# Attention heads on their own 32 rows of the array instead of keys set apart by zeros, in a fused kernel on eight cores

## The chip, the cores and the metric

The kernel runs on the 8 cores of one Trainium2 chip. Each core does the same program on its own batch element of 256 tokens by 128 features; no data passes between cores. The metric is the device time of the slowest core in microseconds, as the median of several runs.

## The reference, cut to what matters

Per batch element there are four stages, each adding its result to the residual: a Mamba-like layer, a mixture of experts, a latent attention, and the same mixture of experts again. The change touches only the attention: 16 heads of 8 features over 256 tokens, with RMS-normalised queries and keys, a causal mask and a softmax. All arithmetic is float32. In outline, with x the normalised tokens of one batch element:

```python
q, k, v = x @ Wq.T, x @ Wk.T, x @ Wv.T          # heads of HD = 8, H = 16; the kernel folds the small products into one table
q, k = rms_norm(q, q_norm_w), rms_norm(k, k_norm_w)   # with a second key part added
s = einsum('thd,shd->hts', q, k) * HD**-0.5
s = where(causal, s, -inf)
p = exp(s - max(s, axis=-1)); p = p / sum(p, axis=-1)
o = einsum('hts,shd->thd', p, v)                # added to x
```

## The kernel before, in words

Heads are taken in four groups of four (NG = 4, HG = 4). Head j of a group sits in partitions 32 j to 32 j + 31 of a transposed tile (SLOT = 32): four times 8 values, namely high and low parts of the query or key, rounded so that products of rounded float32 (F32R) give float32 accuracy together, and a last slot that carries the negated maximum of the row, again as high and low part, against ones on the keys' side. Tokens come in two tiles of 128 (C = 2, P = 128, T = 256). DEC = 384 stands for the three 128x128 blocks that a causal 256x256 matrix has: (0,0), (0,1), (1,1).

Each engine has its own instruction list, and semaphores (wait_ge, then_inc) join them. TensorE's list in attention (attn_pe, L945 to L1132) is written out by hand, at L1084 to L1120. It does, per group:

- turn_pad (L963): two transposes into a PSUM bank, of padded queries or keys. turned_keys (L614 on ScalarE, L1420 on VectorE) and keys_apart (L433 on GpSimd, from k_t) copy each head's 32 partitions into k_z, a tile of 4096 columns that is otherwise zeros (memset at L416), so that a matmul over 64 or 128 rows sees one head's keys only.
- first_mask and first_maxima (L971, L991): the causal mask by a bfloat16 matmul with the identity, then scores of the first token tile of all four heads by one matmul of 128 rows and 512 columns (L1006); second_mask and second_maxima (L979, L1009): the second tile by four matmuls of 64 rows (L1015), two heads in each of two banks.
- VectorE: two reductions, over 512 and 1024 elements (L1438, L1441), then the maxima as high and low part into q_pad (L1446, L1449).
- queries_less_max (L1019): the queries again, now with the maxima, through bank 3, copied by ScalarE (L627; group 3 by VectorE, L1452).
- scores (L1027): transposed scores by four 64-row matmuls (L1040) and four of 128 rows (L1050); group 3 gets its mask by matmuls (L1044, L1053), groups 0 to 2 by GpSimd's hide_future (L444), after ScalarE's exponentials (L671, L676).
- values (L1057): 16 issued matmuls onto 32 columns of the array each (L1069); ScalarE copies the result (L632), for group 2 VectorE (L1454). Then the results are transposed (L1130), divided by their sums and added.

keep_clock (L691) issues matmuls on a tile of zeros whose results nobody reads.

Of the kernel before, what the change touches and what calls it, by code (L numbers as in the profile page):

```python
# [30 lines left out]
def hybrid_kernel(nc, x, front_w, mamba_w, moe_w, latent_w, low_w, w_o_t, out):  # L31
# [15 lines left out]
    SLOT = 32  # L47
    DEC = T + P
# [5 lines left out]
    with ExitStack() as ctx:  # L54
# [17 lines left out]
        mask_ts = sb("mask_ts", [P, 4, P], BF16)  # L72
        mask_st = sb("mask_st", [P, 4, P], BF16)
# [106 lines left out]
        k_z = sb("k_z", [P, NG, HG, T], F32R, stack=attn)  # L180
        k_t = sb("k_t", [P, NG, T], stack=attn)
        neg_max = sb("neg_max", [P, NG, C, HG], stack=attn)
# [44 lines left out]
        s_qt = sem("s_qt"); s_kz_a = sem("s_kz_a"); s_klo_d = sem("s_klo_d"); s_kz_d = sem("s_kz_d"); s_kt1 = sem("s_kt1"); s_kt = sem("s_kt"); s_kz_p = sem("s_kz_p")  # L227
        s_seen = sem("s_seen"); s_m_ps = sem("s_m_ps"); s_max = sem("s_max")
        s_nm = sem("s_nm"); s_q2_ps = sem("s_q2_ps"); s_q2 = sem("s_q2"); s_e_ps = sem("s_e_ps"); s_exp = sem("s_exp")
# [11 lines left out]
        def m_banks(g):  # L241
            return (0, 6) if g == 0 else (4, 2)

        def e_banks(g):
            return (0, 6) if g < NG - 1 else (4, 2)


        def o_bank(g):
            return 7 if g < NG - 1 else 3
# [91 lines left out]
        def _(pool):  # L341
# [26 lines left out]
            def masks():  # L368
# [4 lines left out]
                pool.affine_select(out=mask_ts[:, :, :], in_=mask_ts[:, :, :], compare_op=ALU.is_ge, fill=MASKED,  # L373
                                   base=0, pattern=[[0, 4], [-1, P]], channel_multiplier=1).then_inc(s_const, 1)
                pool.affine_select(out=mask_st[:, :, :], in_=mask_st[:, :, :], compare_op=ALU.is_ge, fill=MASKED,
                                   base=0, pattern=[[0, 4], [1, P]], channel_multiplier=-1).then_inc(s_const, 1)
# [35 lines left out]
            def attention_pads():  # L412

                pool.wait_ge(m_xt_ps, C)
                pool.wait_ge(s_w_lo, 2 * (1 + NE))
                pool.memset(k_z[:, :, :, :].bitcast(F32), 0.0).then_inc(s_pads, 1)  # L416
                for pad in (q_pad, k_pad, v_pad):
                    pool.memset(pad[:, :, :, :], 0.0).then_inc(s_pads, 1)
                pool.wait_ge(s_pads, 4)
                pool.memset(k_pad[:, :, :, 3 * HD:3 * HD + 2], 1.0).then_inc(s_pads, 1)  # L420
                pool.memset(v_pad[:, :, :, HD:HD + 1], 1.0).then_inc(s_pads, 1)
# [11 lines left out]
            def keys_apart(g, heads_):  # L433

                for j in heads_:
                    lanes = slice(SLOT * j, SLOT * (j + 1))
                    pool.tensor_copy(k_z[lanes, g, j, :], k_t[lanes, g, :]).then_inc(s_kz_p, 1)

            def hide_future(g):

                pairs = [[0, HG], [1, P]]
                for c, at_ in enumerate((0, T)):
                    pool.wait_ge(s_exp, 2 * g + c + 1)
                    pool.affine_select(out=probs[:, g % 3, :, at_:at_ + P], in_=probs[:, g % 3, :, at_:at_ + P],  # L444
                                       compare_op=ALU.is_ge, fill=0.0, base=0, pattern=pairs,
# [13 lines left out]
            pool.wait_ge(s_pads, 6)  # L459
# [4 lines left out]
            pool.wait_ge(s_kt1, 1)  # L464
# [5 lines left out]
            pool.wait_ge(s_kz_p, 8)  # L470
            for g in range(NG - 1):
                hide_future(g)

        @block.scalar
        def _(act):
# [105 lines left out]
            def attn_act():  # L581
# [32 lines left out]
                def turned_keys(g):  # L614
                    act.wait_ge(s_kt_ps, 1)
                    for j in range(HG // 2):
                        lanes = slice(SLOT * j, SLOT * (j + 1))
                        act.copy(k_z[lanes, g, j, :], PS[lanes, 4, g * T:(g + 1) * T]).then_inc(s_kz_a, 1)

                def turned_queries(g):  # L620
                    act.wait_ge(s_qt_ps, 1)
                    act.copy(q_t[:, 0, g, :], PS[:, 7, g * T:(g + 1) * T]).then_inc(s_qt, 1)

                def queries_out(g):

                    act.wait_ge(s_q2_ps, g + 1)
                    act.copy(q_t[:, 1, g, :], PS[:, 3, 0:T]).then_inc(s_q2, 1)  # L627

                def values_out(g):

                    act.wait_ge(s_pv, g + 1)
                    act.copy(o_t[:, g, :], PS[:, o_bank(g), 0:T]).then_inc(s_ot, 1)  # L632
# [5 lines left out]
                act.wait_ge(s_pads, 6)  # L638
# [7 lines left out]
                turned_keys(1)  # L646
                key_high(1)
                query_high(1)
                value_columns(1)
                act.wait_ge(s_kz_d, 2)  # L650
                act.copy(k_t[P // 2:P, 1, :], PS[P // 2:P, 4, T:2 * T]).then_inc(s_kt1, 1)
                turned_queries(1)
                act.wait_ge(s_kt_ps, 2)
                act.copy(k_t[:, 2:NG, :], PS[:, 5, :].rearrange("p (g t) -> p g t", g=2)).then_inc(s_kt, 1)
                act.wait_ge(s_qt_ps, 2)
                act.copy(q_t[:, 0, 2:NG, :], PS[:, 3, :].rearrange("p (g t) -> p g t", g=2)).then_inc(s_qt, 1)
                act.wait_ge(s_kt, 1)
                for j in range(HG // 2):
                    lanes = slice(SLOT * j, SLOT * (j + 1))
                    act.copy(k_z[lanes, 2, j, :], k_t[lanes, 2, :]).then_inc(s_kz_a, 1)  # L660
                queries_out(0)

                for g in range(NG):
                    if g >= 2:
                        values_out(g - 2)
# [865 lines left out]
```

## Time and profile before

| | |
|---|---|
| median of 3 runs | 117.44 us (117.04 to 117.69) |
| the profiled execution | 117.61 us |
| its span, slowest core | 115.9 us (other cores 113.6 to 115.4) |
| attention within the span | about 59 to 85.6 us |
| busy on that core: TensorE, ScalarE, VectorE, GpSimd | 105.1, 79.9, 79.3, 46.2 us |
| granted TensorE clock | 1.000 on all cores |

The profile is that of one execution on the slowest core. A line of the list view gives the busy time and the mean of one instruction in ns; a line of a timeline gives the start, the length, the engine, the source line and how many instructions are merged. TensorE's weight loads (PEld) are listed apart from its matmuls (PE); an fp32 matmul is recorded as two passes, a rounded one as one. Recorded matmul lengths hold the pipeline's own delay, so that the distance of starts, not the length, tells what a matmul occupies.

### The profile page before, as it was taken

How to read it: one execution, taken by the hardware profiler on the slowest of the kernel's cores; microseconds unless marked ns; L12 is line 12 of the kernel's file. 1: busy time of each engine (PE TensorE's matmuls, PEld its weight loads, DVE VectorE, ACT ScalarE, POOL GpSimd, SP SyncE). 2: the span in 40 equal slices, each digit the busy share in tenths (PEclk: the TensorE clock that was granted, in tenths of full speed). 3: DMA queues.
4: the chain of work that ended last, by engine and by line, in shares of the span. 5: the costliest groups of instructions: out<-in, count | busy, mean ns of one | idle time of the engine just before them, and what ended most of it. 6: DMA issues, size and time to landing. Idle time of an engine off the chain costs nothing.

```text
span 115.9 us, 2333 instructions; the slowest of 8 cores (113.6 to 115.9 us)
## 1 busy us (share of the span) xinstructions
PE 105.1 (91%) x817; PEld 88.3 (76%) x817; DVE 79.3 (68%) x225; ACT 79.9 (69%) x178; POOL 46.2 (40%) x70
## 2 busy tenths in 40 slices
PE   0279989999999999999999879999989999999991
PEld 0148868977799999999853546666649999999991
DVE  2537069978468646999765689871673895897781
ACT  2540677586879999999435895777177897777720
POOL 6269208999302888999200176444000000000000
DMA  2988006786173055000000000000000007500001
GB/s 49 142 229 313 8 0 191 229 270 221 31 209 127 9 158 204 0 3 6 0 0 0 0 3 0 6 0 0 6 0 0 0 3 156 214 0 0 0 0 45
DMA packets 2939, 8.20 MB, mean 71 GB/s; under 512 B 592, under 2 KB 1008, under 8 KB 2928
## 3 DMA queue, kind: packets, MB, share of 16 engines
q1 hardware_dynamic: 2624, 7.80, 22.3%
q10 hardware_dynamic: 304, 0.27, 1.3%
q8 instruction: 6, 0.10, 0.3%
q14 instruction: 5, 0.04, 0.1%
HBM read 7.91 MB, written 0.15 MB: 70 GB/s over the span
## 4 chain that ended last, share of the span: by engine, by line
PE 77%; DVE 8%; ACT 5%; DMA 5%; issue 2%; DVEq 1%; ACTq 1%; POOL 0%
PE PS L862 8%; PE PS L896 8%; PE PS L867 7%; PE PS L897 7%; PE PS L898 7%; PE PS L863 7%; DMA front_s<-front_w 5%; PE PS L712 3%; PE PS L965 3%; PE PS L1069 3%; PE PS L1050 2%; PE PS L1040 2%; PE PS L732 1%; PE PS L1015 1%; PE PS L694 1%
## 5 line engine op out<-in xcount | busy, mean ns | idle before, releaser
L1300 DVE TENSOR_TENSOR h_lo<-PS,h_hi 128x512 fp32r<-128x512 f32 x34 | 23.2, 686 | 9.9 <-ACT PS L563 9.5
L345 POOL TENSOR_TENSOR w_lo<-raw,w_hi 128x512 fp32r<-128x512 f32 x18 | 22.8, 1294 | 13.5 <-ACT w_hi L490 13.5
L562 ACT ACTIVATE h_hi<-PS 128x512 fp32r<-128x512 f32 (+1 forms) x38 | 22.4, 590 | 4.6 <-PE PS L867 4.6
L563 ACT ACTIVATE PS<-PS 128x512 f32<-128x512 f32 x34 | 20.9, 615 | 0.0
L862 PE MATMUL PS<-XH,w_hi 128*128 128x256 f32 x72 | 20.4, 285 | 0.5 <-DVE XH L1292 0.4
L896 PE MATMUL PS<-h_hi,w_hi 128*128 128x256 f32 x72 | 20.4, 283 | 0.0
L867 PE MATMUL PS<-XL,w_hi 128*128 128x256 f32 x72 | 20.3, 281 | 0.0
L897 PE MATMUL PS<-h_hi,w_lo 128*128 128x256 f32 x72 | 20.2, 280 | 0.0
L898 PE MATMUL PS<-h_lo,w_hi 128*128 128x256 f32 x72 | 20.1, 280 | 0.0
L863 PE MATMUL PS<-XH,w_lo 128*128 128x256 f32 x72 | 20.0, 279 | 0.0
L862 PEld LDWEIGHTS PS<-XH,w_hi 128*128 128x128 f32 x72 | 13.5, 188 | 0.8 <-DVE XH L1292 0.8
L896 PEld LDWEIGHTS PS<-h_hi,w_hi 128*128 128x128 f32 x72 | 13.5, 188 | 0.2
L897 PEld LDWEIGHTS PS<-h_hi,w_lo 128*128 128x128 f32 x72 | 13.6, 188 | 0.0
L867 PEld LDWEIGHTS PS<-XL,w_hi 128*128 128x128 f32 x72 | 13.6, 188 | 0.0
L898 PEld LDWEIGHTS PS<-h_lo,w_hi 128*128 128x128 f32 x72 | 13.5, 188 | 0.0
L863 PEld LDWEIGHTS PS<-XH,w_lo 128*128 128x128 f32 x72 | 13.5, 188 | 0.0
L490 ACT CAST w_hi<-raw 128x512 fp32r<-128x512 f32 x18 | 10.9, 626 | 1.6 <-DMA raw<-moe_w 1.5
L694 PE MATMUL PS<-still 128*128 128x512 bf16 x38 | 9.2, 380 | 0.0
L1350 DVE TENSOR_TENSOR gy<-gates_b,PS 128x256 f32<-128x256 f32 x14 | 5.8, 413 | 0.8 <-PE PS L898 0.8
L694 PEld LDWEIGHTS PS<-still 128*128 128x128 bf16 x38 | 3.6, 98 | 3.5 <-issue 0.2
L1355 DVE TENSOR_TENSOR acc<-acc,gy 128x256 f32<-128x256 f32 x14 | 6.0, 427 | 0.1
L700 PE MATMUL PS<-ident,xn 128*128 128x128 f32 x2 | 0.8, 462 | 5.2 <-DVE xn L1150 5.2
(230 smaller groups left out, 203.3 us busy)
## 6 DMA issues: line engine op xcount, KB each, us to landing
raw<-moe_w SPq DMA_DIRECT2D x9, 512.0 KB, 4.8
gates_b<-gates_d SPq DMA_DIRECT2D x2, 768.0 KB, 5.4
mamba_s<-mamba_w SPq DMA_DIRECT2D x1, 662.0 KB, 6.3
gates_b<-gates_d SPq DMA_DIRECT2D x2, 256.0 KB, 3.8
front_s<-front_w SPq DMA_DIRECT2D x1, 131.0 KB, 3.7
front_s<-front_w ACTq DMA_DIRECT2D x1, 131.0 KB, 5.3
X<-x SPq DMA_DIRECT2D x1, 64.0 KB, 2.2
X<-x ACTq DMA_DIRECT2D x1, 64.0 KB, 2.9
```

The costliest lines, as they stand in the source:

```text
L345: pool.tensor_tensor(w_lo[:, k, part, :], raw[:, k, part, :], w_hi[:, k, part, :].bitcast(F32), ALU.subtract).then_inc(s_w_lo, 1)
L490: act.copy(w_hi[:, k, part, :], raw[:, k, part, :]).then_inc(s_hi_a, 1)
L562: act.activation(h_hi[:, n % RING, cols], PS[:, n % RING, cols], ACT.Silu)
L563: act.activation(whole(n, cols), PS[:, n % RING, cols], ACT.Silu).then_inc(m_hi[m], 1)
L694: pe.matmul(PS[:, bank, :], still[:, 0:P], still[:, :], start=True, stop=True)
L862: pe.matmul(o, hi, XH[:, :], start=True, stop=False)
L863: pe.matmul(o, lo, XH[:, :], start=False, stop=False)
L867: return pe.matmul(o, hi, XL[:, :], start=False, stop=True)
L896: pe.matmul(o, hi, a_hi, start=h == 0 and i == 0, stop=False)
L897: pe.matmul(o, lo, a_hi, start=False, stop=False)
L898: mm = pe.matmul(o, hi, a_lo, start=False, stop=h == 1 and i == 1)
L1300: dve.tensor_tensor(h_lo[:, n % RING, cols], whole(n, cols), h_hi[:, n % RING, cols].bitcast(F32), ALU.subtract).then_inc(m_lo[m], 1)
```

## The change

Tiles and banks: k_z goes; k_t becomes F32R and is used directly. Every matmul of maxima and scores takes one head's 32 partitions (strip(j)). Each head has a PSUM bank with its three blocks side by side (384 columns). Maxima are made for two heads at a time, banks 0 and 1 or 6 and 7; scores in 12 units of one or two heads (E_UNITS), three a group. values writes to banks 0, 1, 6 and 7. VectorE's two small operations on the maxima move to GpSimd (maxima_apart), which handles hide_future by head. VectorE copies the results of groups 0 to 2, ScalarE that of group 3. keep_clock(2, 5) before the first maxima is dropped, and TensorE's list is written anew.

```diff
-        k_z = sb("k_z", [P, NG, HG, T], F32R, stack=attn)
-        k_t = sb("k_t", [P, NG, T], stack=attn)
+        k_t = sb("k_t", [P, NG, T], F32R, stack=attn)
+        M_BANKS = ((0, 1), (6, 7))
+        E_UNITS = (((0, 1), (3, 4)), ((2,), (5,)), ((3,), (3,)),
+                   ((0, 1), (4, 5)), ((2,), (3,)), ((3,), (4,)),
+                   ((2,), (5,)), ((3,), (3,)), ((0, 1), (4, 5)),
+                   ((2,), (3,)), ((0, 1), (4, 5)), ((3,), (3,)))
+        NU = len(E_UNITS) // NG
+        O_BANKS = (0, 1, 6, 7)
...
+            def maxima_apart(g):
+                maxima = neg_max[:, g, :, :].rearrange("p j c -> p c j")
+                nm_hi, nm_lo = (q_pad[:, C * g:C * (g + 1), :, 3 * HD + a] for a in range(2))
+                pool.wait_ge(s_max, 4 * (g + 1))
+                pool.tensor_copy(nm_hi.bitcast(F32R), maxima).then_inc(s_nm, 1)
+                pool.wait_ge(s_nm, 2 * g + 1)
+                pool.tensor_tensor(nm_lo.bitcast(F32R), maxima, nm_hi, ALU.subtract).then_inc(s_nm, 1)
+
+            def hide_future(u):
+                g, heads_ = u // NU, E_UNITS[u][0]
+                pool.wait_ge(s_exp, u + 1)
                 for j in heads_:
+                    seen = causal(probs[:, g % 3, j, :])
+                    pool.affine_select(out=seen, in_=seen, compare_op=ALU.is_ge, fill=0.0, base=0, pattern=[[0, C], [1, P]],
...
-            keys_apart(1, (2, 3))
-            pool.wait_ge(s_kt, 1)
-            keys_apart(2, (2, 3))
-            keys_apart(3, range(HG))
+            maxima_apart(0)
+            maxima_apart(1)
+            hide_future(0)
+            hide_future(1)
+            maxima_apart(2)
+            hide_future(2)
+            hide_future(3)
+            maxima_apart(3)
+            for u in range(4, NU * (NG - 1)):
+                hide_future(u)
...
+                def weights(u):
+                    g, (heads_, banks) = u // NU, E_UNITS[u]
+                    act.wait_ge(s_e_ps, u + 1)
+                    act.activation(probs[:, g % 3, heads_[0]:heads_[-1] + 1, :],
+                                   PS[:, banks[0]:banks[-1] + 1, 0:DEC],
+                                   ACT.Exp).then_inc(s_exp, 1)
...
                 for g in range(NG):
                     if g >= 3:
                         act.wait_ge(s_pv, g - 2)
+                    weights(NU * g)
+                    weights(NU * g + 1)
                     if g + 1 < NG - 1:
                         queries_out(g + 1)
+                    weights(NU * g + 2)
+                act.wait_ge(s_pv, NG)
+                act.copy(o_t[:, NG - 1, :], PS[:, O_BANKS[NG - 1], 0:T]).then_inc(s_ot, 1)
...
+                def maxima(g, pair):
+                    if g >= 1:
+                        pe.wait_ge(s_max, 4 * (g - 1) + 2 * (pair + 1))
+                    elif pair == 0:
+                        pe.wait_ge(s_v, 1)
+                    if g == 0 and pair == 1:
+                        pe.wait_ge(s_kt, 2)
+                        pe.wait_ge(s_qt, 2)
+                    heads_ = (2 * pair, 2 * pair + 1)
+                    banks = M_BANKS[pair]
+                    for b in banks:
+                        pe.matmul(PS[:, b, 0:DEC], ident_b[:, :], mask_ts[:, :, :].rearrange("p k t -> p (k t)"), start=True, stop=False)
+                    pe.wait_ge(s_kt, min(g, 2) + 1)
                     pe.wait_ge(s_qt, min(g, 2) + 1)
+                    for j, b in zip(heads_, banks):
+                        pe.matmul(PS[:, b, 0:P], q_t[strip(j), 0, g, 0:P], k_t[strip(j), g, 0:P], start=False, stop=False)
+                    for j, b in zip(heads_, banks):
+                        mm = pe.matmul(PS[:, b, P:DEC], q_t[strip(j), 0, g, P:T], k_t[strip(j), g, :], start=False, stop=True)
                     mm.then_inc(s_m_ps, 1)
...
+                    if u >= 2:
+                        pe.wait_ge(s_exp, u - 1)
...
+                    masked = g == NG - 1
+                    for j, b in zip(heads_, banks):
+                        pe.matmul(PS[:, b, 0:T], k_t[strip(j), g, 0:P], q_t[strip(j), 1, g, :], start=True, stop=False)
+                    for j, b in zip(heads_, banks):
+                        mm = pe.matmul(PS[:, b, T:DEC], k_t[strip(j), g, P:T], q_t[strip(j), 1, g, P:T], start=False,
+                                       stop=not masked)
+                    if masked:
+                        for b in banks:
+                            mm = pe.matmul(causal(PS[:, b, 0:DEC]), ident_b[:, :], mask_st[:, :, :], start=False, stop=True)
+                    mm.then_inc(s_e_ps, 1)
+
+                def values(g):
+                    pe.wait_ge(s_max, 4 * NG - 2 if g < 2 else 4 * NG)
+                    if g < NG - 1:
+                        pe.wait_ge(s_seen, HG * (g + 1))
                     else:
+                        pe.wait_ge(s_exp, NU * NG)
...
+                maxima(0, 0)
+                maxima(0, 1)
+                maxima(1, 0)
...
+                maxima(1, 1)
                 queries_less_max(0)
+                maxima(2, 0)
                 scores(0)
+                scores(1)
+                maxima(2, 1)
                 queries_less_max(1)
+                scores(2)
+                maxima(3, 0)
+                scores(3)
+                maxima(3, 1)
+                scores(4)
                 queries_less_max(2)
+                scores(5)
                 values(0)
+                scores(6)
+                scores(7)
+                queries_less_max(3)
+                scores(8)
+                values(1)
+                scores(9)
+                scores(10)
+                values(2)
+                scores(11)
+                values(3)
...
+                def greatest(g, pair):
+                    dve.wait_ge(s_m_ps, 2 * g + pair + 1)
+                    scored = PS[:, M_BANKS[pair][0]:M_BANKS[pair][1] + 1, 0:DEC]
+                    heads_ = slice(2 * pair, 2 * pair + 2)
+                    dve.tensor_reduce(neg_max[:, g, heads_, 0], scored[:, :, 0:P], AX.X, ALU.max, negate=True).then_inc(s_max, 1)
+                    dve.tensor_reduce(neg_max[:, g, heads_, 1], scored[:, :, P:DEC], AX.X, ALU.max, negate=True).then_inc(s_max, 1)
```

## Rows read from the trace of the kernel before

**Rows 1.** The page's busy times: us, share of the span, instructions of each engine.

```profile
PE 105.1 (91%) x817; PEld 88.3 (76%) x817; DVE 79.3 (68%) x225; ACT 79.9 (69%) x178; POOL 46.2 (40%) x70
```

**Rows 2.** Chain that ended last, by time, in attention: start, us, what.

```profile
64.86 0.42 DVE k_z L1424
...
66.36 0.30 DVE k L1413
...
66.68 0.41 ACT k_pad L603
...
67.67 1.13 PE PS L965 x8
```

**Rows 3.** Busy time by stretch: stretch, length, engines, PEclk, DMA share, GB/s.

```profile
30.00:58.00 28.00, 27.88 (x234) 27.30 (x234) 20.87 (x60) 24.93 (x51) 17.73 (x17) 1.00 0.24 77
69.10:75.90 6.80, 6.72 (x49) 4.21 (x53) 5.66 (x10) 4.32 (x8) 4.18 (x9) 1.00 0.01 2
75.90:81.60 5.70, 5.70 (x86) 3.60 (x85) 2.43 (x5) 4.59 (x8) 1.95 (x4) 1.00 0.00 0
```

**Rows 4.** Timeline of the weight loads, 64 to 83 us: start, length, engine, line.

```profile
74.72 0.12 PEld L989 LDWEIGHTS PS<-mask_ts,ident_b 128*128 128x128 bf16 x2
75.05 0.30 PEld L1015 LDWEIGHTS PS<-k_z,q_t 64*128 64x128 f32 x4 [0.21 <-issue]
75.48 0.20 PEld L965 LDWEIGHTS PS<-ident,q_pad 128*128 128x128 f32 x2
75.85 0.59 PEld L1069 LDWEIGHTS PS<-probs,v_pad 128*32 128x32 f32 x16 [0.17 <-issue]
76.63 0.30 PEld L1040 LDWEIGHTS PS<-q_t,k_z 64*128 64x128 f32 x4 [0.20 <-issue]
...
78.76 0.30 PEld L1040 LDWEIGHTS PS<-q_t,k_z 64*128 64x128 f32 x4 [0.20 <-DVE q_t L1452]
...
80.15 0.81 PEld L1069 LDWEIGHTS PS<-probs,v_pad 128*32 128x32 f32 x24 [0.23 <-issue]
...
81.61 0.86 PEld L1130 LDWEIGHTS PS<-ident,o_t 128*128 128x128 f32 x8 [0.20 <-issue]
```

**Rows 5.** Timeline of the matmuls, 59 to 67 us.

```profile
60.05 1.15 PE L958 MATMUL PS<-w_all,xa_t 32*128 32x160 f32 x16
61.13 2.55 PE L694 MATMUL PS<-still 128*128 128x512 bf16 x11
...
65.17 0.38 PE L976 MATMUL PS<-mask_ts,ident_b 128*128 128x512 bf16 x1
65.39 0.38 PE L989 MATMUL PS<-mask_ts,ident_b 128*128 128x256 bf16 x2
...
66.15 0.47 PE L1006 MATMUL PS<-k_z,q_t 128*128 128x512 f32 x1
```

**Rows 6.** Timeline of ScalarE: two instructions behind each other.

```profile
73.30 0.37 ACT L627 CAST q_t<-PS 128x256 fp32r<-128x256 f32 x1 [0.60 <-PE PS L965]
73.57 0.60 ACT L676 ACTIVATE probs<-PS 128x512 f32<-128x512 f32 x1
```

**Rows 7.** Groups of instructions by shape, 59 to 86 us: busy, mean ns, idle before.

```profile
L1441 DVE TENSOR_REDUCE neg_max<-PS 128x4 f32<-128x1024 f32 x4 | 4.9, 1222 | 0.4 <-PE PS L1015 0.3
...
L444 POOL TENSOR_SCALAR_AFFINE_SELECT probs<-probs 128x512 f32<-128x512 f32 x6 | 3.8, 635 | 3.9 <-ACT probs L671 2.3 <-ACT probs L676 1.7
...
L1438 DVE TENSOR_REDUCE neg_max<-PS 128x4 f32<-128x512 f32 x4 | 2.7, 686 | 0.6 <-PE PS L1006 0.6
...
L676 ACT ACTIVATE probs<-PS 128x512 f32<-128x512 f32 x4 | 2.4, 597 | 0.0
...
L627 ACT CAST q_t<-PS 128x256 fp32r<-128x256 f32 x3 | 1.1, 372 | 1.8 <-PE PS L965 1.8
```

**Rows 8.** Groups of GpSimd over the whole span: small operations.

```profile
L364 POOL TENSOR_TENSOR head_in<-head_of 128x8 f32<-128x8 f32 x1 | 0.2, 203 | 0.1
...
L372 POOL CAST iota<-iota_i 128x8 f32<-128x8 int32 x1 | 0.2, 189 | 0.1
```

More of the change, by code:

```diff
@@ L945, in attn_pe @@
             def attn_pe():
-                halves = [slice(P // 2 * i, P // 2 * (i + 1)) for i in range(2)]
                 keep_clock(8, 0)
@@ L956, in attn_pe @@
                         for i in (2 * half, 2 * half + 1):
[L957 to L959 removed]
+                            mm = pe.matmul(PS[:, i, c * 2 * P:c * 2 * P + (NSEC + 1) * HG * HD], xa_t[strip(i), rows(c)],
+                                           w_all[strip(i), :, :, :].rearrange("p s j e -> p (s j e)"), start=True, stop=True)
                     mm.then_inc(s_qkvm_ps, 1)
@@ L967, in turn_pad @@
                     return mm
-                def first_mask(g):
-                    narrow = m_banks(g)[1]
-                    if g >= 2:
-                        pe.wait_ge(s_max, 2 * g - 1)
-                    pe.matmul(PS[:, narrow, :].rearrange("p (j t) -> p j t", j=HG), ident_b[:, :], mask_ts[:, :, :],
-                              start=True, stop=False)
-                def second_mask(g):
-                    wide = m_banks(g)[0]
-                    if g == 1:
-                        pe.wait_ge(s_kt, 1)
-                    if g >= 2:
-                        pe.wait_ge(s_max, 2 * g)
-                    for b in range(2):
-                        both = PS[:, wide + b, :].rearrange("p (j t) -> p j t", j=2)
-                        pe.matmul(both[:, :, P:T], ident_b[:, :], mask_ts[:, 0:2, :], start=True, stop=False)
@@ L1009, in second_maxima @@
-                def second_maxima(g):
-                    wide = m_banks(g)[0]
-                    for c in range(C):
-                        for b in range(2):
-                            both = PS[:, wide + b, :].rearrange("p (j t) -> p j t", j=2)
-                            mm = pe.matmul(both[:, :, rows(c)], q_t[halves[b], 0, g, P:T],
-                                           k_z[halves[b], g, 2 * b:2 * b + 2, rows(c)], start=False, stop=c == C - 1)
+                def maxima(g, pair):
[11 more added lines that the diff above has]
+                    pe.wait_ge(s_kt, min(g, 2) + 1)
+                    pe.wait_ge(s_qt, min(g, 2) + 1)
+                    for j, b in zip(heads_, banks):
+                        pe.matmul(PS[:, b, 0:P], q_t[strip(j), 0, g, 0:P], k_t[strip(j), g, 0:P], start=False, stop=False)
+                    for j, b in zip(heads_, banks):
+                        mm = pe.matmul(PS[:, b, P:DEC], q_t[strip(j), 0, g, P:T], k_t[strip(j), g, :], start=False, stop=True)
@@ L1093, in attn_pe @@
-                turn_keys(1)
-                pe.wait_ge(s_v, 2)
-                turn_queries(1)
-                first_mask(1)
-                first_maxima(1)
-                second_mask(1)
-                second_maxima(1)
+                pe.wait_ge(s_klo_d, 1)
+                for g in range(2):
+                    turn_pad(k_pad, (4, 7)[g], 0, g).then_inc(s_kt_ps, 1)
+                pe.wait_ge(s_qlo, 1)
+                for g in range(2):
+                    turn_pad(q_pad, (5, 6)[g], 0, g).then_inc(s_qt_ps, 1)
@@ L1101, in attn_pe @@
+                maxima(0, 0)
+                maxima(0, 1)
+                maxima(1, 0)
+                pe.wait_ge(s_klo, 1)
+                for g in range(2, NG):
+                    mm = turn_pad(k_pad, 5, (g - 2) * T, g)
+                mm.then_inc(s_kt_ps, 1)
+                pe.wait_ge(s_qlo, 2)
+                for g in range(2, NG):
+                    mm = turn_pad(q_pad, 4, (g - 2) * T, g)
+                mm.then_inc(s_qt_ps, 1)
+                maxima(1, 1)
                 queries_less_max(0)
-                first_mask(2)
```

220 lines of the change are left out of this document (51 added, 169 removed).

## Prediction, made before the changed kernel was run

> **What bounds the kernel now.** I read the page's busy shares first, then the busy time by stretch, then the chain of work that ended last in order of time, then TensorE's weight loads over attention, because their starts show what one block of matmuls costs. TensorE is the busiest engine with 105.1 of 115.9 us [rows 1]; the MoE stages on either side are untouched, so only attention, 64.2 to 81.6 us, counts. Its chain has two parts. Until 67.67 it goes from engine to engine: transposed keys, DVE's copies into k_z, DVE's second half of the keys, ACT's rounding, TensorE again [rows 2]. From there to 81.6 it stays on TensorE, which is busy 6.72 of 6.80 us and then 5.70 of 5.70; DVE has 5.66 and then 2.43 in those stretches [rows 3]. So after 69 us a DVE or ACT step saved is worth nothing unless TensorE's own list gets shorter, and that list is what I price.
>
> **What a block costs.** "Rows" of the array change between 128 (transposes, masks), 64 (L1015, L1040) and 128x32 (L1069). The starts of the weight loads [rows 4] give whole blocks, refilling included: two masks of 256 columns and the change to 64 rows, 74.72 to 75.05, 0.33 us; four 64-row matmuls as two waves of two, and back, 75.05 to 75.48, 0.43; two transposes and a change, 75.48 to 75.85, 0.37; values of one group, 75.85 to 76.63, 0.78. Two masks without a change take 0.22 (512 columns of mask take 65.17 to 65.39 [rows 5]), so a change costs about 0.10. Within a 0.43 block 0.11 is the first weight load, 0.11 each of the two waves, 0.10 the change back.
>
> **The new PE list by part.** Masks for two heads are now 2 x 384 columns: 0.33 plus a change 0.10 = 0.43. The strips behind them are again two waves (128 columns, then 256; the second waits for its weights), 0.43. So maxima of a head pair cost 0.86, eight times. Alone, a scores unit (256, then 128 columns) is 0.43 less 0.05 = 0.37, one head or two alike; directly behind strips it adds only its streams, 0.17. That 32-row strips run two at a time like 64-row halves is seen at L958: 16 passes of 160 columns from 60.05 to 61.13 [rows 5]; at 2 cycles a column, 0.133 us each, one after the other they would need 2.1.
>
> **The start.** Without k_z (copies by DVE and ACT, 32 partitions each) the keys and queries of groups 0 and 1 are four 0.37 us ACT copies [rows 7]; ACT starts the next 0.27 after a copy's start (73.30 to 73.57 [rows 6]). Before, four transposed key tiles were there at 64.83, just ahead of 64.86 [rows 2]; the first two are there 0.22 sooner, 64.61, and group 0's queries 0.5 after them, 65.11 (a transpose each 0.11, which runs on undisturbed); copies 64.65 to 65.02 and 65.15 to 65.52; masks stream from 65.17 as before [rows 5] to 65.49 (the two still matmuls of keep_clock are gone); strips start 65.59 where L1006 started at 66.15 [rows 5]. DVE, free of L1424, ends its second k at 65.33 and not 66.66 [rows 2], but ACT gets to key_high(1) only behind those four copies, at 65.96 (before 66.68). POOL's key_low(1) ends 66.86. The memset of k_z and POOL's eight copies go at no gain: the memset ran in the MoE stage, after which POOL stood waiting for ACT's query_high, and the copies ran beside TensorE's busy list.
>
> **To values(0).** From 65.17: eight maxima 6.85; scores 0 and 1 behind maxima (2,0) 0.28, scores 3 and 4 0.17 each, scores 2 and 5 alone 0.37 each, 1.36; eight transposes of groups 2 and 3, 0.93; q2 of groups 0 to 2 1.01. Waits: 0.09 for the second query copy (66.06), 0.21 for DVE's first two reductions. Sum 10.4, so values(0) starts at 75.6; before 75.85. The reductions hide: DVE's 0.686 for 512 elements and 1.222 for 1024 [rows 7] make 0.42 for 256, and with some 0.07 of overlap between neighbours (an estimate) 0.95 a pair, 7.6 for all eight, within 9.7 us of list. The last end at 75.8, and that they are early brings nothing, since TensorE's list has q2(3) only behind values(0) and scores 6 and 7.
>
> **The rounding on POOL.** Nearest rows are 0.19 for an 8-wide copy and 0.20 for an 8-wide subtraction [rows 8]; with 0.05 at each wait 0.5 us from maximum to nm. Queued behind its waits for s_max are hide_future units. nm is ready at 68.6, 71.5, 73.7 and 76.3, its transposes' turn comes at 69.8, 72.1, 74.9 and 76.9: free, with 0.5 us spare at the tightest; without that cover 0.5 once for the last group. hide_future over 256 elements lies between 0.19 and 0.635 [rows 7, 8]; I take 0.40 (linear). Values(2) needs the two of unit 8, ready at 79.5, its turn is 79.8; at 0.635 each it starts 0.2 late.
>
> **From values(0) on.** Before: 75.85 to the transposes of the results, 81.61 [rows 4], 5.76. After: values(0) 0.78; scores 6 and 7 0.49; q2(3) 0.37; a wait of 0.16 for the exponentials of unit 6; scores 8 0.37; values(1) 0.78; scores 9 with a mask 0.59; scores 10 with two masks 0.69; values(2) 0.78; scores 11 with a mask to its end 0.49; then a new wait: its results land 0.17 later, the exponentials of 384 elements take 0.49 (between 0.372 for 256 and 0.597 for 512 [rows 7]; on the path here, so +-0.1), with semaphores 0.75 in all; values(3) 0.78. Sum 7.03. Group 3's scores cost 1.83 in three units with three changes of mode where one block of 1.39 (78.76 to 80.15 [rows 4]) did, and values(3) could begin on the first half of the heads before; now it waits for unit 12 of 12, and nothing is left to put in front of it. A pair's exponentials, 768 elements, I take as 0.81, between 0.597 and twice that; ACT is never late elsewhere. The results' DVE copies and their banks 0, 1, 6, 7 hold nobody up: the maxima are long read.
>
> **Sum.** 75.6 + 7.03 = 82.6 against 81.61: 1.0 us later (start and maxima -0.25, tail +1.27). All that follows shifts with it. The profiled execution took 117.61 (span 115.9 and 1.7 around it), so 118.6 for the same; it stands 0.17 above the median of 117.44, so 118.45 as a median.
>
> **A rule weighed.** The window over the MoE shows 234 full-array matmuls with as many weight loads in 28 us, 0.12 a pair for 256 columns [rows 3]: loads run beside matmuls of the same rows. The Trainium skill ("TensorE: Matmul & The Clock Gate", "Part 3: Packing small matmuls — row/col tiling") says that weight loads overlap matmuls in flight only where the row group differs. By that rule the seven waves of scores 0, 1, 3 and 4 that follow on the same strips would cost up to 0.1 more each.
>
> **Rivals.**
> (A) Waves that follow on the same strip can't load ahead, up to 0.11 for each of seven waves: +0.6, 119.1. The MoE rows speak against it. 0.05.
> (B) Faster: a block of 32-row strips is cheaper than the 0.43 of 64 rows, because a quarter of the array refills and empties sooner. The new list has 15 blocks that are entered from another mode; 0.11 less in each is 1.65, and the time is 116.8. It decides from 0.36 a block (break-even). L958's last matmuls and the next stretch at 61.13 show no shorter refill [rows 5]. 0.14.
> (C) No change: blocks come out about 0.04 cheaper and POOL and ACT fit with less waiting, and the net is 0 to +0.55: 117.4 to 118.0, taken as 117.8. The sum has about 30 changes of mode at 0.10; an error of 0.02 in each is 0.6. 0.22.
> (D) Strips of 32 rows don't run in pairs when both write a bank each: the second head's streams add 8 x 0.16 for maxima and 4 x 0.16 for paired scores, +1.9, 120.4. L958 speaks against it. 0.04.
> (E) The clock: granted is 1.00 in every stretch, which is 2.4 GHz [rows 3]; the change takes two still matmuls away and makes matmuls narrower. At half, streams of values and masks alone (4 x 0.6 and 16 x 0.16) cost 4 us more: about 122.5. Between 67.67 and 81.6 nothing kept the clock before, and it held. 0.03.
>
> **How the numbers follow.** The forecast is 118.45 with 0.52; its own range is 118.0 to 119.1. About 0.5% (0.6 us) is what a measurement of this kernel can tell from no change. Slower by more: forecast, A, D, E, 0.64. Same: C, 0.22. Faster: B, 0.14. The range reaches down over C and the nearer half of B, and up over A, and leaves out D, E and the rest of B: 117.1 to 119.6.
>
> **What would show it.** In the profile after: weight loads of strips begin 0.43 before the next mode's, masks 0.43 before the strips; first strips near 65.6; values(0) near 75.6; reductions of 256 elements at 0.42 and an idle DVE between pairs; nm without anyone waiting for POOL; a wait of TensorE for ACT's last exponentials of 0.5 to 0.7 before the last values, which begin near 81.85; results' transposes 1.0 later than 81.61. I am wrong if a strip block is under 0.36, if q2 waits for POOL, or if the last wait is hidden.

## The result, and the profile after

The changed kernel takes 119.2 us (median of 4 runs), the kernel before on the same chip 117.56; the ratio is 1.013, with an interval of 1.008 to 1.019. It is slower. One of the four executions took 133.82 with two cores at a mean granted clock of 0.80, and 5 of 13 executions of the kernel before on the second chip below took 127.1 to 127.7 with two or more cores at 0.83; the ratios leave such executions out (without its one the changed kernel's median is 118.73), and no trace shows where in the kernel those cores lost their clock.

The profiled execution took 118.66 against the forecast's 118.6 for the same. That is luck: both parts of the forecast's sum were too short (below), by 0.37 us together, and the profiled core happened to begin its attention 0.37 us earlier than that of the kernel before.

First the page of the kernel after: its span, then busy us, share and instructions of each engine.

```profile
span 116.9 us, 2380 instructions; the slowest of 8 cores (115.9 to 116.9 us)
PE 105.7 (90%) x832; PEld 88.5 (76%) x832; DVE 77.3 (66%) x225; ACT 78.0 (67%) x175; POOL 41.6 (36%) x75
```

Against [rows 1] VectorE, ScalarE and GpSimd have 2 to 5 us less to do each, and TensorE 0.6 more. The engines that were relieved were not the ones that set the time.

Now the weight loads over attention (start, us, engine, line, operation), the view of [rows 4]: first one line of the kernel before, where its attention begins, then those of the kernel after.

```profile
64.16 0.42 PEld L965 LDWEIGHTS PS<-ident,k_pad 128*128 128x128 f32 x4 [0.98 <-DVE k_pad L1417]
```

```profile
63.79 0.42 PEld L959 LDWEIGHTS PS<-ident,k_pad 128*128 128x128 f32 x4 [0.98 <-DVE k_pad L1371]
...
65.27 0.21 PEld L980 LDWEIGHTS PS<-k_t,q_t 32*128 32x128 f32 x2 [0.37 <-issue]
...
66.90 0.11 PEld L976 LDWEIGHTS PS<-mask_ts,ident_b 128*128 128x128 bf16 x2 [0.34 <-DVE neg_max L1379]
67.33 0.18 PEld L980 LDWEIGHTS PS<-k_t,q_t 32*128 32x128 f32 x2 [0.32 <-issue]
...
67.76 0.42 PEld L959 LDWEIGHTS PS<-ident,k_pad 128*128 128x128 f32 x4
...
70.23 0.18 PEld L980 LDWEIGHTS PS<-k_t,q_t 32*128 32x128 f32 x2 [0.32 <-issue]
70.34 0.19 PEld L982 LDWEIGHTS PS<-k_t,q_t 32*128 32x128 f32 x2
70.44 0.19 PEld L1008 LDWEIGHTS PS<-q_t,k_t 32*128 32x128 f32 x2
70.57 0.18 PEld L1010 LDWEIGHTS PS<-q_t,k_t 32*128 32x128 f32 x2
...
75.39 0.59 PEld L1027 LDWEIGHTS PS<-probs,v_pad 128*32 128x32 f32 x16
76.17 0.19 PEld L1008 LDWEIGHTS PS<-q_t,k_t 32*128 32x128 f32 x2 [0.20 <-issue]
...
76.55 0.20 PEld L959 LDWEIGHTS PS<-ident,q_pad 128*128 128x128 f32 x2
77.26 0.21 PEld L1008 LDWEIGHTS PS<-q_t,k_t 32*128 32x128 f32 x2 [0.51 <-issue]
...
79.73 0.59 PEld L1027 LDWEIGHTS PS<-probs,v_pad 128*32 128x32 f32 x16 [0.21 <-issue]
80.51 0.18 PEld L1008 LDWEIGHTS PS<-q_t,k_t 32*128 32x128 f32 x1 [0.20 <-issue]
...
81.81 0.62 PEld L1027 LDWEIGHTS PS<-probs,v_pad 128*32 128x32 f32 x16 [0.83 <-issue]
82.62 0.86 PEld L1084 LDWEIGHTS PS<-ident,o_t 128*128 128x128 f32 x8 [0.20 <-issue]
```

Read three marks, and take their distances, as a core's attention begins up to 2 us earlier or later than another's: first transposes of keys, values(0), transposes of the results. Before, keys started at 64.16 and values(0) at 75.85, so the distances were 11.69 on this core (11.68 on most others, the figure used below) and 5.76, 17.44 in all. After they are 75.39 - 63.79 = 11.60 and 82.62 - 75.39 = 7.23, 18.83. So +1.4 us, all of it behind values(0); the other cores show the same within 0.02, except for one first stretch of 11.76. That the span grew only by 1.0 is the start: this core began attention at 63.79, the slowest core before at 64.16. From the transposes of the results to the end of the span nothing changed: 34.29 us before, 34.28 after. (Below, "11.60 / 7.23" stands for these two distances.)

The chain that ended last in the kernel after (start, us, what), its two stops on ScalarE:

```profile
76.67 0.48 ACT probs L637
77.15 0.14 issue
77.29 0.38 PE PS L1008 x2
...
81.20 0.50 ACT probs L637
81.70 0.14 issue
81.84 0.86 PE PS L1027 x16
```

Before, this stretch had TensorE busy for all of 5.70 us [rows 3]; after, by the busy time by stretch, for 6.23 of 7.20:

```profile
69.00:75.40 6.40, 6.40 (x54) 4.03 (x53) 4.89 (x10) 4.41 (x10) 3.07 (x10) 1.00 0.01 3
75.40:82.60 7.20, 6.23 (x87) 3.74 (x86) 1.91 (x5) 4.06 (x8) 2.67 (x8) 1.00 0.00 0
```

Its list is 0.5 us longer there, and 1.0 us is spent waiting for exponentials.

### The profile page after: what moved, and what is told of

The parts are those of the page before. It is cut to its first block, busy times and chain, and to the rows that moved or that the text cites. A ratio compares the mean times of both kernels' runs of the same rounds, so it can differ in the third digit from the quotient of the medians.

```text
span 116.9 us, 2380 instructions; the slowest of 8 cores (115.9 to 116.9 us)
## 1 busy us (share of the span) xinstructions
PE 105.7 (90%) x832; PEld 88.5 (76%) x832; DVE 77.3 (66%) x225; ACT 78.0 (67%) x175; POOL 41.6 (36%) x75
## 4 chain that ended last, share of the span: by engine, by line
PE 77%; DVE 8%; ACT 6%; DMA 5%; issue 2%; ACTq 1%; DVEq 0%
PE PS L858 8%; PE PS L892 8%; PE PS L863 7%; PE PS L893 7%; PE PS L894 7%; PE PS L859 7%; DMA front_s<-front_w 5%; PE PS L959 3%; PE PS L708 3%; PE PS L1027 3%; PE PS L976 2%; PE PS L1008 2%; PE PS L980 2%; PE PS L728 1%; PE PS L690 1%
## 5 line engine op out<-in xcount | busy, mean ns | idle before, releaser
L637 ACT ACTIVATE probs<-PS 128x384 f32<-128x384 f32 (+1 forms) x12 | 7.0, 597 | 3.6 <-PE PS L1010 2.2
L690 PE MATMUL PS<-still 128*128 128x512 bf16 x36 | 8.6, 380 | 0.0
```

What stands on the lines that cost most here:

```text
L690: pe.matmul(PS[:, bank, :], still[:, 0:P], still[:, :], start=True, stop=True)
```

## Experiments

All diffs are against the changed kernel, cut to what matters. Three chips were used. On the second one (after_again, x_tail, x_mask256, x_nomask2) the granted clock is 1.00 in both MoE stages; on the other two it is 0.81 for parts of them in every trace, the kernel before has a mean clock of 0.95 and 0.98 there, and everything takes longer. So each run is compared with the kernel before on its own chip, and by the two distances. A second look at the changed kernel itself, on the second chip:

> The changed kernel as it is, beside the others of this group on their chip, to see how it stands against the kernel before where the granted clock dips: on the chip of the last group TensorE had 13/16 of its clock for some 27 to 33 us of both MoE stages, and in the runs x_nomask and x_modes half of it for 17 to 24 us from the middle of attention on. Theory one, those dips belong to the two edited kernels: here attention stays at 1.00, stretches of 11.60 and 7.24, a ratio of 1.013 to the kernel before. Theory two, the changed attention itself is near losing its clock: some cores show half a clock for a few us in it, as one core of x_dve did, and the ratio is above 1.02.

118.91 us against 117.37, ratio 1.014 (1.009 to 1.019), 11.60 / 7.24. The result repeats.

**x_last: the wait in front of the last values.** Group 3's last scores go to a bank that is free earlier, and ahead of values(2).

```
-    ((2,), (3,)), ((0, 1), (4, 5)), ((3,), (3,)))
+    ((2,), (3,)), ((0, 1), (4, 5)), ((3,), (2,)))
-    if u >= 2:
+    if u == 11:
+        pe.wait_ge(s_exp, 9)
+    elif u >= 2:
...
-    values(2)
     scores(11)
+    values(2)
     values(3)
```

> The changed kernel, with only its tail mended: the last scores unit goes to PSUM bank 2 instead of 3, so that it needs no exponentials to be out of the way, and stands in TensorE's list ahead of values(2) instead of behind it. In the changed kernel 11.60 us pass from the first transposes of the keys to values(0) and 7.24 from there to the transposes of the results. My theory, TensorE's own list plus one exposed wait for ScalarE: the first stretch stays 11.60; the second falls by 0.6 to 6.6, since values(2) now covers the last exponentials; the time is about 0.6 below the changed kernel's, some 118.5 median. Rival, the tail is long only through the number of blocks: nothing moves (7.2). Rival, GpSimd's zeroing is what values(2) and what follows wait for: no gain either.

Its weight loads:

```profile
65.28 0.42 PEld L959 LDWEIGHTS PS<-ident,k_pad 128*128 128x128 f32 x4 [0.98 <-DVE k_pad L1373]
...
76.88 0.59 PEld L1029 LDWEIGHTS PS<-probs,v_pad 128*32 128x32 f32 x16
...
82.64 0.62 PEld L1029 LDWEIGHTS PS<-probs,v_pad 128*32 128x32 f32 x16 [0.24 <-issue]
83.45 0.86 PEld L1086 LDWEIGHTS PS<-ident,o_t 128*128 128x128 f32 x8 [0.20 <-issue]
```

11.60 / 6.57, as expected. The idle time of the weight loads before the last values falls from 0.83 to 0.24, and no wait is left in it: values(2) and values(3) follow each other in one mode, and their 32 matmuls run without a gap (1.64 us in the chain). The exposed exponentials cost 0.66. Time: 122.18 against 121.10, ratio 1.009 (1.007 to 1.011), and 0.56 below x_dve, the next run, whose attention is as long as the changed kernel's on seven of eight cores.

**x_dve: the rounding back on VectorE.** These lines follow each group's reductions; GpSimd's maxima_apart goes.

```
+dve.wait_ge(s_max, 4 * (g + 1))
+dve.scalar_tensor_tensor(nm_hi.bitcast(F32R), maxima, 1.0, maxima, ALU.mult, ALU.max).then_inc(s_nm, 1)
+dve.wait_ge(s_nm, 2 * g + 1)
+dve.tensor_tensor(nm_lo.bitcast(F32R), maxima, nm_hi, ALU.subtract).then_inc(s_nm, 1)
```

> The changed kernel with one part undone: VectorE rounds the maxima into high and low part again, GpSimd only zeroes the future. My theory says the move was free, because nm was ready 0.5 us or more before its transposes' turn: 11.60 and 7.24 both within 0.1, the time as the changed kernel's (119). Rival, GpSimd as a late link: the stretch to values(0) gets 0.3 to 0.5 shorter for each group that waited. Rival on the other side, VectorE is the bound of the maxima: its 4 x 0.45 us come back and the first stretch grows by 1 to 1.8.

11.60 / 7.24 on seven cores, and 7.90 in the second stretch of core 2, whose clock was 0.57 in the mean of 83 to 87 us; 122.74 us against 121.10, ratio 1.012 (1.006 to 1.018). Which engine rounds makes no difference.

**x_modes: the price of a visit to other rows.** Four tiny full-row matmuls stand between maxima and scores that follow on the same 32-row strips.

```
+    if u in (0, 1, 3, 4):
+        pe.matmul(PS[:, banks[0], 0:64], still[:, 0:P], still[:, 0:64], start=True, stop=True)
```

> The changed kernel with four matmuls of 64 columns over all 128 rows, on zeros, put ahead of scores units 0, 1, 3 and 4, which otherwise run on behind strips of 32 rows without a change: this prices a change of mode by itself. Their streams are 4 x 0.027 = 0.1 us. My theory, each visit to another mode costs 0.10 going out, 0.10 coming back and 0.11 for the first weights: some 0.3 each, the first stretch grows by 1.2 to 12.8, the second stays 7.24. Rival, changes are free and only streams count: 0.1 in all. If it is 1.2, a change is the unit in which the changed kernel pays.

Weight loads of core 3, the only one that kept its clock in attention:

```profile
65.45 0.42 PEld L959 LDWEIGHTS PS<-ident,k_pad 128*128 128x128 f32 x4 [0.99 <-DVE k_pad L1373]
...
72.31 0.10 PEld L1008 LDWEIGHTS PS<-still 128*128 128x128 bf16 x1
72.45 0.18 PEld L1010 LDWEIGHTS PS<-q_t,k_t 32*128 32x128 f32 x2
...
78.40 0.59 PEld L1029 LDWEIGHTS PS<-probs,v_pad 128*32 128x32 f32 x16
```

12.95 in the first stretch, +1.35, or 0.34 a visit (expected 0.3). This is the order of what the new list pays wherever it changes rows for little work. On the other seven cores the clock fell, and the kernel took 130.57 (ratio 1.078). Here, after core 2 of x_dve, is what the prediction's rival E spoke of, with 0.03.

**x_nomask: no causal mask in the maxima** (so the maxima also see keys of the future).

```
-    for b in banks:
-        pe.matmul(PS[:, b, 0:DEC], ident_b[:, :], mask_ts[:, :, :].rearrange("p k t -> p (k t)"), start=True, stop=False)
```

> The changed kernel without the mask matmuls of the maxima (16 of 384 columns, and 8 changes of mode with them): it leaves out the causal mask where the row maxima are taken, so the maxima are over future keys too, which a softmax allows as long as nothing underflows; the mask of the weights stays. My theory, TensorE's list is the bound: it loses 8 x 0.43 = 3.4 us, until VectorE's 8 x 0.95 becomes the bound, which ends its last maxima about 2 us earlier; the first stretch falls from 11.60 to about 9.6, the second may grow by 0.3, and the time is 1.6 to 2 below the changed kernel's, about 117.3. Rival, a chain of dependencies (VectorE's reductions and ScalarE's copies) sets this stretch: under 0.5 gained.

129.44 us, ratio 1.068 (1.066 to 1.071): slower than the kernel before by 8 us, for 16 matmuls less than the changed kernel. The busy time by stretch of its slowest core (behind the length come the busy times of the five engines, then the granted clock):

```profile
66.00:69.00 3.00, 2.04 (x19) 1.37 (x17) 2.04 (x7) 2.07 (x7) 0.91 (x3) 1.00 0.01 3
...
69.00:70.00 1.00, 1.00 (x10) 0.87 (x8) 1.00 (x3) 0.07 (x1) 0.20 (x2) 0.78 0.00 0
70.00:72.00 2.00, 2.00 (x10) 1.13 (x8) 1.00 (x3) 1.10 (x2) 0.21 (x1) 0.50 0.00 0
72.00:88.00 16.00, 15.28 (x111) 9.46 (x114) 6.23 (x13) 8.04 (x15) 5.75 (x18) 0.50 0.00 1
```

From 66 to 69 TensorE was busy for 2.04 of 3 us, with transposes and then with narrow matmuls on strips, from 69 to 70 all the time; from there on it had 1.2 GHz, not 2.4, for more than 20 us, and so it went on all eight cores. The expectation for the list went unanswered, so it was asked again, with eight still matmuls of 512 columns in place of the 16 masks, ahead of each group's first pair:

```
+    if pair == 0:
+        for b in banks:
+            pe.matmul(PS[:, b, :], still[:, 0:P], still[:, :], start=True, stop=True)
```

> As x_nomask, maxima without the causal mask (left out where the row maxima are taken, weights are still masked), but with two matmuls of 512 columns on zeros ahead of the first head pair of each group, 8 in all, where the changed kernel has 16 masks of 384: TensorE's columns over all rows fall from 6144 to 4096 and changes of mode from 8 to 4. x_nomask lost half its clock from about 68 us on, so that it couldn't tell what bounds the first stretch. If the clock holds here: TensorE's list as the bound gives 11.60 - 4 x 0.43 + 4 x 0.10 = 10.3; a chain through VectorE gives over 11.2. If the clock is lost again on most cores, the columns streamed through full rows decide it and not the visits to that mode.

10.91 / 7.24 on the five cores that kept the clock; the other three lost it between 75 and 77 (10.4 to 10.6 in the second stretch); 126.67 us, its executions from 121.8 to 133.2. The first stretch got shorter by 0.69, which lies between the two theories (1.3 and at most 0.4). Two of the weight loads of core 0, which kept its clock, show why:

```profile
65.69 0.11 PEld L977 LDWEIGHTS PS<-still 128*128 128x128 bf16 x2 [0.84 <-DVE neg_max L1380]
...
73.09 0.18 PEld L1009 LDWEIGHTS PS<-q_t,k_t 32*128 32x128 f32 x1 [0.76 <-issue]
```

In that stretch TensorE is busy for 9.39 of 10.90 us, in the changed kernel for 11.39 of 11.60. So 2.0 us of work went and 1.3 came back as waits, first for VectorE's reductions, then twice for ScalarE (its exponentials come just before 73.09 in the chain). TensorE's list bounds the maxima in the changed kernel, but by about 0.7 us only; behind it the other engines set the pace.

**x_mask256 and x_late384: is it the masks' width?** x_mask256 takes the masks out in front of the strips, and puts them behind, on the diagonal blocks alone, by a call behind each pair's maxima and the scores that run on from them:

```
+    def late_masks(g, pair):
+        for b in M_BANKS[pair]:
+            mm = pe.matmul(causal(PS[:, b, 0:DEC]), ident_b[:, :], mask_ts[:, 0:BLOCKS:2, :], start=False, stop=True)
```

> The changed kernel with the masks of the maxima behind the strips instead of ahead, over the two diagonal blocks only (2 x 256 columns a pair instead of 2 x 384), and scores units run on behind strips of maxima where they did. Streams fall by 8 x 0.107 = 0.85 us, one change of mode goes (scores 2 to maxima (3,0)), but VectorE gets each maximum 0.1 to 0.4 later. My theory: 11.1 for the first stretch, 7.24 for the second. Rival, a chain through VectorE sets the first stretch: 11.6 or more. On the clock: if what holds it is that masks stream through all rows, these shorter ones may lose it, as x_nomask did without any: half a clock on most cores, stretches of 12 and 11.

Cores that kept the clock: 11.15 / 7.24, as expected (11.1): 0.45 less, where 16 x 128 columns are 0.85. Of the rest 0.32 is a start that no mask covers now: VectorE's first reduction begins 2.36 us behind the first transposes (core 1), in the changed kernel 2.04. Cores 0, 4 and 6 lost it. The busy time by stretch of core 0:

```profile
71.00:72.00 1.00, 1.00 (x12) 0.82 (x12) 1.00 (x3) 0.72 (x3) 0.94 (x3) 1.00 0.00 0
72.00:73.00 1.00, 1.00 (x10) 0.51 (x10) 0.54 (x2) 0.95 (x2) 0.46 (x3) 0.60 0.00 0
```

TensorE was busy all the time when the clock fell, with 12 short matmuls in the last us. That core took 12.47 / 11.51. Over six runs the time was 118.57 (all cores at full clock) to 129.83, median 125.9. x_late384 is the same with the mask over all 384 columns:

> As x_mask256 (masks of the maxima behind the strips), with one thing undone: each mask is again 384 columns wide, so that TensorE streams the changed kernel's 6144 mask columns over all rows and not 4096; order and changes of mode are those of x_mask256, which took 11.15 us for the first stretch on cores with a full clock and lost half the clock on three of eight cores in its profile. If mask columns are what holds the clock: 1.00 on all cores here. If the order or the changes do: lost on several cores again. Where the clock holds, TensorE's list as the bound makes the first stretch 8 x 0.107 longer, 11.9 to 12.0; a VectorE chain gives under 11.6. The second stretch stays 7.24.

```profile
64.50:76.40 11.90, 11.21 (x86) 7.34 (x86) 8.16 (x20) 7.40 (x20) 4.82 (x15) 1.00 0.01 2
```

The clock holds on all cores, and the distances are 11.90 / 7.24: 0.75 more than with 256 columns, where 2048 columns are 0.85. Time 121.28 against 119.32, ratio 1.016 (1.010 to 1.023). So the wide masks cost nearly what their columns take, which a chain through VectorE (under 11.6) would not give, and they seem to pay for the clock; as the two ran on different chips, x_guard below asks the second half again on one chip.

**x_tail: the units of group 3.** Unit 8 goes to the free banks 6 and 7, and group 3 has two units of a pair of heads in place of three units; both stand ahead of values(2).

```
-    ((2,), (5,)), ((3,), (3,)), ((0, 1), (4, 5)),
-    ((2,), (3,)), ((0, 1), (4, 5)), ((3,), (3,)))
+    ((2,), (5,)), ((3,), (3,)), ((0, 1), (6, 7)),
+    ((0, 1), (4, 5)), ((2, 3), (2, 3)))
...
     values(2)
-    scores(11)
     values(3)
```

> The changed kernel with its tail rearranged further: group 2's pair unit goes to banks 6 and 7 and so doesn't wait for ScalarE's exponentials of unit 6; group 3 has two scores units of two heads each instead of three, the second in banks 2 and 3, both ahead of values(2). The first stretch stays 11.60. The second was 7.24, and 6.58 with the last wait covered (x_last). My theory, TensorE's list and its waits: the stall ahead of scores 8, 0.35, goes, one unit with mask, 0.59, goes; 6.0 in all, and the time 1.2 below the changed kernel's. Rival, ScalarE's exponentials or GpSimd's zeroing are next in line: 6.3 to 6.6. The clock should hold, since nothing of full rows is taken away but one mask.

Its weight loads:

```profile
63.41 0.42 PEld L960 LDWEIGHTS PS<-ident,k_pad 128*128 128x128 f32 x4 [0.98 <-DVE k_pad L1375]
...
75.01 0.59 PEld L1032 LDWEIGHTS PS<-probs,v_pad 128*32 128x32 f32 x16
...
76.17 0.20 PEld L960 LDWEIGHTS PS<-ident,q_pad 128*128 128x128 f32 x2
76.53 0.18 PEld L1013 LDWEIGHTS PS<-q_t,k_t 32*128 32x128 f32 x2 [0.17 <-issue]
...
79.09 0.59 PEld L1032 LDWEIGHTS PS<-probs,v_pad 128*32 128x32 f32 x16 [0.21 <-issue]
80.19 0.62 PEld L1032 LDWEIGHTS PS<-probs,v_pad 128*32 128x32 f32 x16 [0.51 <-issue]
81.01 0.86 PEld L1088 LDWEIGHTS PS<-ident,o_t 128*128 128x128 f32 x8 [0.20 <-issue]
```

11.60 / 6.00, as expected, and 117.44 us against 117.37: ratio 1.001 (0.998 to 1.005), 1.5 below the changed kernel on this chip (expected 1.2). Taking most of the tail's waits and one unit away makes the change neutral.

**x_both and x_guard: both repairs together.** x_both is x_tail with x_mask256's masks. x_guard adds two things for the clock: group 0 keeps its 384-wide masks in front, and one still matmul of 512 columns follows queries_less_max(0).

```
+    if g == 0:
+        for b in banks:
+            pe.matmul(PS[:, b, 0:DEC], ident_b[:, :], mask_ts[:, :, :].rearrange("p k t -> p (k t)"), start=True, stop=False)
...
     queries_less_max(0)
+    pe.wait_ge(s_v, 2)
+    keep_clock(1, 3)
```

> x_tail and x_mask256 together. On cores with a full clock the two savings add up: 11.15 and 6.00 us, 17.15, against 17.44 for the kernel before and 18.84 for the changed one. The clock is lost on some cores, as in x_mask256, and the slowest core then takes 4 to 12 us more. If the savings shared a cause, the sum would be over 17.4.

> x_both with clock kept where it costs little: group 0's masks stand ahead of their strips again with 384 columns, where TensorE waits for ScalarE's copies anyway, and one matmul of 512 columns on zeros follows the transposes of queries_less_max(0), ahead of another wait; 5120 columns over all rows instead of 4096. First stretch 11.1 to 11.25, second 6.00. If the clock holds on all cores, the time is 0.1 to 0.3 us below the kernel before's, too little to be told from it; if it is lost on some, 5120 columns are still too few, and 4 us or more are added.

x_both: 11.15 / 6.06 on six cores; cores 0 and 6 fell to half clock twice, 14.05 / 9.76 on core 0; 125.16 us. In each of its five executions two to four cores had a mean clock of 0.89 to 0.92; in the twelve of x_guard, on the same chip, none was below 0.97. x_guard, weight loads:

```profile
65.43 0.42 PEld L960 LDWEIGHTS PS<-ident,k_pad 128*128 128x128 f32 x4 [0.98 <-DVE k_pad L1390]
...
76.26 0.59 PEld L1039 LDWEIGHTS PS<-probs,v_pad 128*32 128x32 f32 x16
...
82.31 0.86 PEld L1103 LDWEIGHTS PS<-ident,o_t 128*128 128x128 f32 x8 [0.20 <-issue]
```

10.83 / 6.05 with the clock at 1.00 in attention on all cores: 0.56 us less attention than the kernel before. Time 118.98 against 119.32 over 12 and 17 runs, ratio 0.996 (0.993 to 0.9995). It is the fastest version of the changed layout, and ahead of the kernel before by less than the 0.5% that the prediction called measurable. The first stretch came out 0.3 shorter than expected: group 0's front masks run while ScalarE copies the keys and queries, where TensorE has nothing else, and VectorE's first reduction begins 2.03 us behind the first transposes, as in the changed kernel, not 2.36.

## Why the prediction was right, and where it was not

The sign and the mechanism hold: TensorE's hand-written list bounds attention, and a layout that relieves the other engines but adds changes of mode and an exposed wait to that list is slower. x_tail shows it from the other side: with shorter waits and a unit less the loss is gone. The time 118.45 was forecast, 119.2 measured, just above the forecast's own 118.0 to 119.1, and attention grew by 1.39, not 1.0. By its steps:

- **The start.** First strips 1.42 behind the keys' transposes; measured 65.27 - 63.79 = 1.48 by the weight loads and 1.51 by the matmuls (before 1.98 by the matmuls). Of 0.56 us forecast 0.47 was gained. It did not last: the second half of the keys is transposed 67.76 - 63.79 = 3.97 behind the first, before 3.51 ([rows 2], 67.67). Before, TensorE waited there for the other engines; now its own three pairs of maxima fill the time. The gain comes behind that point, 7.63 to values(0) where it was 8.18.
- **The list to values(0)** was mis-sized. 10.0 us from the first strips; measured 75.39 - 65.27 = 10.12. Together with the start the gain was 0.08, not 0.25. Group 1's first pair waited for VectorE's first two reductions as priced, 0.21 us: its masks load at 66.90, [0.34 <-DVE], where group 0's second strips, at 66.26, and a block of 0.43 would have made it 66.69.
- **The tail** was mis-sized too: 7.03 forecast, 7.23 measured. Scores 6 and 7 took 76.55 - 76.17 = 0.38, not 0.49, as both run in one block. That left less cover for unit 6's exponentials: from 76.55 to 77.26 there are 0.71 where the prediction had 0.37 + 0.16, so that the 0.11 saved was lost again and 0.07 more. The new wait, forecast at 0.75, was shown to cost 0.66 by x_last, but only as what could be hidden; from the last strips at 80.51 to the last values it is 1.30, forecast 1.24. An exponential's end and the next weight load are 0.11 apart (77.15 to 77.26), not the 0.05 assumed for each semaphore. Two slips of the prediction change nothing in the sum: its terms for group 3's scores give 1.77, not 1.83 (measured 0.58, 0.70 and 0.49), and what values(3) could begin on before was the first token tile of the keys for all heads, not the first half of the heads.
- **What the tail is made of.** Of the +1.47 (7.23 against 5.76), 0.66 is the wait behind unit 11 (7.23 to 6.57). Another 0.57 is unit 8's wait and the third unit of group 3 (6.57 to 6.00): q2(3) to scores 8 is 0.36 in x_tail, 0.71 after. The last 0.24 remains in x_tail: its list reaches values(2) after 4.08 us, before 4.30 [rows 4], but from there to the results it needs 1.92, before 1.46. Of these 0.46, 0.28 is a wait, as the last pair's exponentials still end behind values(2). The other 0.18 is none: the 32 matmuls of values(2) and values(3) took 1.64 without a gap in x_last, and 1.46 without a gap before. What makes them longer is not shown.
- **Rounding on GpSimd** is free, as forecast, with 0.37 us to spare at the tightest, group 3, where 0.5 was priced. GpSimd's timeline after:

```profile
75.68 0.20 POOL L440 CAST q_pad<-neg_max 128x8 fp32r<-128x8 f32 x1 [0.30 <-DVE neg_max L1379]
75.97 0.21 POOL L442 TENSOR_TENSOR q_pad<-neg_max,q_pad 128x8 fp32r<-128x8 f32 x1
```

  It is ready at 76.18, and its transposes load at 76.55; x_dve confirms.
- **Durations bounded from both sides** fit: ScalarE's 384 elements took 0.49, 768 took 0.81, VectorE's 256 took 0.42, GpSimd's 256 took 0.38 to 0.41.
- **Rival A** (loads on the same strips can't run ahead) is refuted. The loads at 70.23, 70.34, 70.44 and 70.57 follow each other on the same strips at 0.10 to 0.13, less than a load's own 0.19, and scores 3 and 4 added the 0.17 us each that was priced without the rival's 0.1 a wave. That goes against the rule that the prediction weighed, of the Trainium skill ("TensorE: Matmul & The Clock Gate", "Part 3: Packing small matmuls — row/col tiling"). **Rival D** is refuted by the same rows: both heads of a pair take one wave. **Rival B** (cheap strip blocks) as well: masks to strips is 0.43 (66.90 to 67.33), strips to the next mode 0.43 (67.33 to 67.76). **Rival C** (no change, at most 0.55 more) fails by the 1.39 that attention grew.
- **Rival E** did not happen in the profile after nor in after_again's, but its reasoning was wrong. "Between 67.67 and 81.6 nothing kept the clock before, and it held" took a clock that held for one that holds with a margin. x_nomask, x_nomask2, x_modes, x_mask256 and x_both lost it by small edits to this stretch, on one to eight cores, and attention on such a core then took 3 to 7 us longer (3.2 in x_nomask2, 6.6 in x_both). The prediction had 4 us, but its own terms, 4 x 0.6 and 16 x 0.16, add up to 5.0. Its 0.03 was low for what small edits to this list bring about.

What stays open: why some cores keep the clock where others, running the same list, lose it. That full-array work helps it is shown by x_guard beside x_both, for group 0's wide masks and the still matmul together and not for each alone; for the masks alone only x_late384 beside x_mask256 speaks, and those ran on two chips.

## What to carry to other kernels

Where one engine's list is the bound, count what an edit does to that list (changes of mode at about a third of a us a visit, matmul columns, the waits it can't fill) before counting what it saves on the others. Put the last producer of a chain ahead of independent work: three small scores units, with the last one behind values(2), and a wait ahead of unit 8 cost 1.23 us, where the new layout gained 0.08 up to values(0). And before you take "useless" full-array matmuls out of a stretch of short ones, look at the granted clock of every core over several executions; a few such matmuls where TensorE waits anyway can be worth more than the columns that they cost (x_guard: 6 us below x_both).

## What the runs showed of the hardware that was not expected

- The granted clock in attention is near an edge. Leaving out 16 mask matmuls made eight cores fall to 0.50 (1.2 GHz) between 67 and 70 us, for 20 to 24 us; four added matmuls of 64 columns did so on seven cores. Stretches at half clock lasted from 3.4 us (x_dve, core 2) to 24 us. In x_mask256 the engine was busy for all of the us before the fall.
- A visit from 32-row strips to all 128 rows and back cost 0.34 us, with a single matmul of 64 columns in it (x_modes). The Trainium skill ("TensorEngine Tiling (Array Packing)", "Key Properties") says that a change of the tiling mode drains TensorE; the trace agrees, with this price.
- On two of the three chips the granted clock was 0.81 for parts of both MoE stages in every trace, and 1.00 in attention between them where no half clock showed. Busy time by stretch of x_last:

```profile
44.00:48.00 4.00, 4.00 (x32) 4.00 (x31) 3.29 (x8) 4.00 (x9) 3.92 (x5) 0.81 0.03 14
...
66.00:86.00 20.00, 19.48 (x184) 12.03 (x183) 11.89 (x30) 11.12 (x25) 7.03 (x22) 1.00 0.01 2
```

  The Trainium skill ("TensorE: Matmul & The Clock Gate", "Part 1: The HAM clock gate (the "warmup" mystery)") states a current limit that gives a die 13/16 of its clock once three of its cores run dense matmuls. 0.81 is that share, and it shows in the dense stages alone; but on the third chip the same stages, on all eight cores, kept 1.00, and there the measurement decides.
